# A vision tower on eight cores: the first attention pair weighed earlier, the value bias stored four times, the last partial sums added by TensorE

**Profile.** The page is one execution under the profiler, slowest core; times in us unless marked ns, Lnnn a source line. Parts: engine busy times, 40 slices in busy tenths (PEclk is TensorE's granted clock), DMA queues, the critical chain, the costliest instruction groups (busy, mean ns, idle before and its releaser), DMA issues. The chain is left out here.

```text
span 625.4 us, 10243 instructions; the slowest of 8 cores (620.6 to 625.4 us)
## 1 busy us (share of the span) xinstructions
PE 597.4 (96%) x3568; PEld 423.1 (68%) x3568; DVE 460.7 (74%) x744; ACT 429.1 (69%) x551; POOL 317.5 (51%) x542
## 2 busy tenths in 40 slices
PE   8878999999999999999999999999998999999897
PEld 3346777888877777877777787777775444666653
DVE  2876879867777677877778978887996766650845
ACT  5774677677777777677676676676656777688632
POOL 1455657864553760981682286077165105370545
PEclk9998999999999999999999999999999999999999
DMA  8200002000000000000000000000014000027054
GB/s 165 41 0 2 1 1 22 2 1 0 2 1 1 1 1 1 0 2 1 1 1 0 1 1 1 2 1 1 1 30 99 3 1 2 2 40 145 0 104 94
DMA packets 9234, 12.03 MB, mean 19 GB/s; under 512 B 4458, under 2 KB 5290, under 8 KB 9162
## 3 DMA queue, kind: packets, MB, share of 16 engines
q1 hardware_dynamic: 7968, 11.04, 8.8%
q0 software_dynamic: 784, 0.34, 0.5%
q10 hardware_dynamic: 432, 0.00, 0.0%
HBM read 11.42 MB, written 0.29 MB: 19 GB/s over the span
## 5 line engine op out<-in xcount | busy, mean ns | idle before, releaser
L1240 ACT ACTIVATE ga.attn<-at.banks 128x1024 f32<-128x1024 f32 x128 | 131.7, 1029 | 116.9 <-PE at.banks L917 101.9
L1558 DVE TENSOR_TENSOR over.attn_lo<-ga.attn,ga.attn_hi 128x1024 fp32r<-128x1024 f32 x128 | 165.5, 1293 | 4.2
L1586 DVE TENSOR_REDUCE at.peaks<-at.banks 128x1 f32<-128x512 f32 x144 | 95.7, 686 | 60.3 <-PE at.banks L980 43.8
L1242 ACT ACTIVATE ga.attn<-ga.attn 128x1024 f32<-128x1024 f32 x128 | 136.1, 1063 | 4.1
L915 PE MATMUL at.banks<-ga.qhi,ga.khi 128*128 128x512 f32 x256 | 109.1, 426 | 0.9 <-DVE ga.klo L1544 0.8
L929 PE MATMUL at.banks<-ga.attn_hi,ga.Vhi 128*128 128x512 f32 x256 | 108.5, 424 | 1.1 <-DVE ga.attn_hi L1554 1.1
L917 PE MATMUL at.banks<-ga.qhi,ga.klo 128*128 128x512 f32 x256 | 101.7, 397 | 0.0
L916 PE MATMUL at.banks<-ga.qlo,ga.khi 128*128 128x512 f32 x256 | 101.3, 396 | 0.0
L930 PE MATMUL at.banks<-ga.attn_hi,ga.Vlo 128*128 128x512 f32 x256 | 101.2, 395 | 0.0
L1554 DVE CAST ga.attn_hi<-ga.attn 128x1024 fp32r<-128x1024 f32 x128 | 96.6, 755 | 6.2 <-ACT ga.attn L1242 5.9
L933 PE MATMUL at.banks<-over.attn_lo,ga.Vhi 128*128 128x512 f32 x256 | 79.9, 393 | 0.1
(11 more groups left out here) (273 smaller groups left out, 889.2 us busy)
## 6 DMA issues: line engine op xcount, KB each, us to landing
tok.x<-x SPq DMA_DIRECT2D x8, 256.0 KB, 7.6
over.spread<-routed SPq DMA_DIRECT2D x12, 160.0 KB, 5.7
over.spread<-routed SPq DMA_DIRECT2D x6, 256.0 KB, 6.1
over.spread<-routed SPq DMA_DIRECT2D x4, 224.0 KB
over.w1raw<-w SPq DMA_DIRECT2D x2, 340.0 KB, 4.8
over.w3raw<-w SPq DMA_DIRECT2D x2, 340.0 KB, 6.7
over.spread<-routed SPq DMA_DIRECT2D x10, 64.0 KB
over.down<-w SPq DMA_DIRECT2D x1, 576.0 KB, 7.8
```

What stands on the lines that cost most here:

```text
L1240: act.activation(attn[:, i % SLOTS, :], both, ACT.Relu).then_inc(relu_made, 1)
L1242: act.activation(attn[:, i % SLOTS, :], attn[:, i % SLOTS, :], ACT.Square).then_inc(squared, 1)
L1558: dve.tensor_tensor(attn_lo[:, i % SLOTS, :], attn[:, i % SLOTS, :], attn_hi[:, i % SLOTS, :].bitcast(F32), ALU.subtract).then_inc(lo_made, 1)
L1586: dve.tensor_reduce(peaks[:, h, c:c + 1], bank(step), AX.X, ALU.max).then_inc(taken_by_dve, 1)
```

**Old kernel.**

| | us |
|---|---|
| median of 3 runs | 626.19 (625.21 to 627.35) |
| the profiled execution, its own time | 627.18 |
| its span, slowest core (all cores 620.6 to 625.4) | 625.4 |
| TensorE busy | 597.4 (96%) |
| VectorE busy | 460.7 (74%) |
| ScalarE busy | 429.1 (69%) |
| GpSimd busy | 317.5 (51%) |

**Task.**

```python
h = tok(x)                                    # 64 channels, 4096 tokens of each image
# gated attention unit (H = 128, S = 128)
uv = silu(layernorm_rms(h) @ W_uv + b_uv)
u, v, base = uv[:, :H], uv[:, H:2*H], uv[:, 2*H:]
q, k = base * gamma[0] + beta[0], base * gamma[1] + beta[1]
attn = square(relu(q @ k.T / sqrt(S)))
h = h + (u * (attn @ v)) @ W_o + b_o
# causal attention (4 heads), then a mixture of 8 experts, two of them taken
x = x + causal_attention(rmsnorm(x)) @ wo.T
for e in range(8):
    out = out + weights[:, e:e+1] * ((silu(flat @ w1[e].T) * (flat @ w3[e].T)) @ w2[e].T)
return h + (x + out)
```

**Change tried.** Three things are changed. The plan weighs pair 0 ahead of the scores of pair 4, the moments of the last eight tiles and the last scales; `value` of chunk 1 goes ahead of `key_rest` of chunk 2, and `value` of chunk 2 from the jobs of pair 1 to those of pair 2, its `rest` from pair 2 to pair 3. The bias of the values is stored four times side by side, so that its product reads a plain row instead of one repeated by a zero stride. In the experts, TensorE multiplies the copied partial sums by `folded` (two stacked identities of 64), which transposes and adds them in one product; the copy is done in two halves, and VectorE adds once instead of twice.

```diff
+        chain.ready()
+        chain.then(pool.tensor_copy(bv[:, GH:CT * GH].rearrange("p (t c) -> p t c", c=GH), bcast(bv[:, 0:GH], 1, CT - 1)))
...
-        ("turn_h", 3), ("key_high", 2), ("moments", 3), ("key_rest", 2), ("value", 1), ("value_high", 1), ("rows", 3), ("scales", 2),
-        ("split", 4)]
+        ("turn_h", 3), ("key_high", 2), ("value", 1), ("value_high", 1), ("key_rest", 2), ("rows", 3), ("weigh", 0),
+        ("scores", 4), ("moments", 3), ("scales", 2), ("split", 4)]
...
-    jobs[2].append(("rows", 4))
+    jobs[2] += [("value", 2), ("value_high", 2), ("rows", 4)]
...
-    for c in range(2, CHUNKS):
+    jobs[3].append(("rest", 2))
+    for c in range(3, CHUNKS):
         jobs[2 * c - 3] += [("value", c), ("value_high", c)]
         jobs[2 * c - 2].append(("rest", c))
...
-        pairs = [[("weigh", t)], [("scores", t + AHEAD)] if t + AHEAD < ALL_PAIRS else []]
+        pairs = [[("weigh", t)] if t else [], [("scores", t + AHEAD)] if 0 < t < ALL_PAIRS - AHEAD else []]
...
-                pe.matmul(out.rearrange("p (t c) -> p t c", c=GH), parts.ones[:], bcast(parts.bv[:], 1, CT), start=True, stop=False,
-                          skip_group_check=True)
+                pe.matmul(out, parts.ones[:], bv[:], start=True, stop=False, skip_group_check=True)
...
+            pool.tensor_tensor(folded[:], ident[:, 0:C], ident[:, C:2 * C], ALU.add).then_inc(folded_made, 1)
...
             def turn_y(n):
                 turn_free(("y", n))
-                pe.wait_ge(yT_made, n + 1)
+                pe.wait_ge(folded_made, 1)
                 for t in range(CT):
-                    last = pe.transpose(pT[:, t * P:(t + 1) * P], yT[:, n, t * P:(t + 1) * P], ident[:])
+                    if t % 2 == 0:
+                        pe.wait_ge(yT_made, 2 * n + t // 2 + 1)
+                    last = pe.matmul(pT[:, t * C:(t + 1) * C], yT[:, n, t * P:(t + 1) * P], folded[:], start=True, stop=True)
...
-                act.activation(yT[:, n, :], pY[:, n, :], ACT.Copy).then_inc(yT_made, 1)
+                for half in (slice(0, CH // 2), slice(CH // 2, CH)):
+                    act.activation(yT[:, n, half], pY[:, n, half], ACT.Copy).then_inc(yT_made, 1)
...
-                chain.then(dve.tensor_tensor(result[:, tiles, :], y[:, :, 0:C], X3[:, tiles, :], ALU.add))
-                chain.ready()
-                chain.then(dve.tensor_tensor(result[:, tiles, :], y[:, :, C:2 * C], result[:, tiles, :], ALU.add))
+                chain.then(dve.tensor_tensor(result[:, tiles, :], y, X3[:, tiles, :], ALU.add))
```

More of the change, by code:

```diff
@@ L174, in __init__, with make @@
         self.ones = m.sb("ones", [C, P], F32R)
-        self.bv = m.sb("bv", [C, GH], F32R)
+        self.bv = None
         self.ident = m.sb("ident", [P, P], BF16)
-    def make(self, pool, chain, weights, zeros, scratch, made):
+    def make(self, pool, chain, weights, zeros, scratch, bv, made):
         weights.wait(pool, "uv")
@@ L188, in make @@
         chain.then(pool.tensor_copy(self.ones[:], scratch[0:C, :]))
-        chain.then(pool.tensor_copy(self.bv[:], zeros[:]))
+        chain.then(pool.tensor_copy(bv[:, 0:GH], zeros[:]))
         chain.ready()
-        chain.then(pool.tensor_copy(self.bv[0:1, :], weights["bv"][0:1, :]))
+        chain.then(pool.tensor_copy(bv[0:1, 0:GH], weights["bv"][0:1, :]))
         chain.then(pool.tensor_copy(zeros[32:33, :].bitcast(F32R), weights["bv"][32:33, :]))
         chain.ready()
-        chain.then(pool.tensor_tensor(self.bv[32:33, :], weights["bv"][32:33, :], zeros[32:33, :], ALU.subtract))
+        chain.then(pool.tensor_tensor(bv[32:33, 0:GH], weights["bv"][32:33, :], zeros[32:33, :], ALU.subtract))
+        chain.ready()
+        chain.then(pool.tensor_copy(bv[:, GH:CT * GH].rearrange("p (t c) -> p t c", c=GH), bcast(bv[:, 0:GH], 1, CT - 1)))
         chain.ready()
@@ L682, in attentions @@
             idle = g.sb("idle", [P, CH], BF16)
+            bv = g.sb("bv", [C, CT * GH], F32R)
             scratch = g.sb("scratch", [P, P])
@@ L1347, in _ @@
             chain = Chain(pool, pool_chain)
-            parts.make(pool, chain, weights, zeros, scratch, gated_parts)
+            parts.make(pool, chain, weights, zeros, scratch, bv, gated_parts)
             def constant_rows():
@@ L1755, in experts @@
         result = m.sb("result", [P, OWN, C])
+        folded = m.sb("folded", [P, C])
         pA = m.ps("pA", [P, A_BANKS, 512])
@@ L1779, in experts @@
         yT_made = m.sem("yT_made")
+        folded_made = m.sem("folded_made")
         out_made = m.sem("out_made")
@@ L1995, in finish @@
             def finish(n):
+                y = pT[:, 0:CT * C].rearrange("p (t c) -> p t c", c=C)
                 tiles = slice(n * CT, (n + 1) * CT)
-                y = pT[:].rearrange("p (t c) -> p t c", c=2 * C)
                 wait_ready(dve, ("y", n))
                 dve.wait_ge(x3_added, 1)
-                chain.then(dve.tensor_tensor(result[:, tiles, :], y[:, :, 0:C], X3[:, tiles, :], ALU.add))
-                chain.ready()
-                chain.then(dve.tensor_tensor(result[:, tiles, :], y[:, :, C:2 * C], result[:, tiles, :], ALU.add))
+                chain.then(dve.tensor_tensor(result[:, tiles, :], y, X3[:, tiles, :], ALU.add))
                 chain.ready()
```

**Forecast.** TensorE was taken to bound the kernel, hardly waiting after the opening. Opening 0.8, value bias 0.1 and end 0.4 gave 1.3 us, from 626.2 to 624.9 us; the forecast was 624.8 us, range 622.6 to 626.9.

**After the run.** New time over old: 1.0032, so close to no change.

| | before | after |
|---|---|---|
| median, 15 runs each | 626.64 us (625.21 to 627.98) | 628.48 us (627.71 to 630.06) |
| profiled execution, its own time | 627.18 | 627.71 |
| its span, slowest core (all cores) | 625.4 (620.6 to 625.4) | 625.8 (621.8 to 625.8) |
| TensorE busy | 597.4 | 602.3 |

The ratio is 1.0032 (95% interval 1.0022 to 1.0043): 1.8 us slower by the medians, where 1.4 us less was forecast.

A forecast was written before the change was run, and what follows sets the result against it.

The forecast's parts named there:

- The clock will sag much as before, since TensorE still waits for the same chain.: Opening: clock granted at 0.66 from 61 to 66 us before was to sag much the same after the change.
- the strongest way to the other side: Opening: broken-up waits hold the clock low some 5 us longer after chunk 4's rows, scales later; 628 us; slower given 0.09.
- Scores of pair 6 ahead of chunk 4's keys, 1.4 us; net gain 0.8 us.: Opening: six products of about 0.23 us go ahead of chunk 4's base, 1.4 us; net gain 0.8 us.
- The chain to chunk 4's rows starts 0.6 us later.: Opening: moments now run after chunk 3's rows, so the chain through VectorE's scales and GpSimd's split starts about 0.6 us later.
- What is won in the opening should last.: After the opening TensorE hardly waits, so time won there should last; no size of its own.
- The value bias gains 0 to 0.2 us, its slot is set by the change to 64 rows.: Value bias product without broadcast read: gain 0 to 0.2 us; 0.37 us idle put down to the change from 128 to 64 rows.
- The end gains 0.4 us, the turn in the middle is even.: Experts: one addition (0.42 us) leaves the last chain, split copy costs about 0.15 us; gain 0.4 us, first half's turn about even.
- The sum.: Whole kernel: 0.8 + 0.1 + 0.4 = 1.3 us gained, from 626.2 to 624.9 us.

**Why the prediction was wrong.**

The main cause: the new order broke TensorE's long waits in the opening into many short ones, and behind them its clock stayed at the half level for 10.2 to 13.7 us on five of the eight cores of the profiled execution. Before, it had been low for 6.8 us on each core behind 44 us, and half or all of that fell ahead of the rows of chunk 4, where it cost nothing: the cores with all of it there took 67.9 us from the transposes of chunk 3 to the first product of the gated output, and so did every core of the kernel before when its waits were filled with extra products. With extra products put into the waits of the changed kernel, all eight cores kept the full clock behind 44 us and the kernel took 626.5 us instead of 628.5, level with the kernel before (ratio 0.9996, 0.9984 to 1.0007).

It is not the whole loss. On average the slowest core's span grew by 1.4 us, from 625.1 (the kernel before in the comparison runs) to 626.5, and the time outside it by 0.4, from 1.8 to 2.25. The last product's new form makes every core of the changed kernel about 0.3 us later (0.5 lost in the experts, 0.2 won at the end), so an estimate from these figures leaves 1.1 us to the opening. Taking the new order out again gave back little: with the old order in the changed kernel the ratio was 1.0025 (1.0012 to 1.0039), and the new order alone in the kernel before gave 1.0011 (0.9997 to 1.0025). The first of these had the short low stretches of before, but its experts were 0.35 us longer still than the changed kernel's.

Point by point:

- *"The clock will sag much as before, since TensorE still waits for the same chain."* This step failed. It counted the waits that end last and not how little TensorE does between 52 and 62 us: it waits four or five times there, and from 52 to 58 it is busy for 3.41 of 6 us on the slowest core and 2.6 to 3.0 on the other four with a long low stretch. Before, it was busy without a break from 52 to 58. Little work is not enough to explain it, though: the three cores without a long stretch were busy for 2.6 to 2.9 us there too, and what set them apart in the record is a low stretch of 3.4 us near 26 us. In all 15 executions 32% of the cores of the changed kernel had a mean clock under 0.989, with spans of 626.0 us on average; those at 0.9945 or more took 622.7. Under 0.989 lay 28% with the new order alone, 5% with the old order put back, 5 to 7% of the kernel before, and none with the waits filled. The profiles say the same: with the new order and no filling 12 of 24 cores had a low stretch of 10.2 or 13.7 us, with the old order one of 40. With eight cores, and the slowest of them measured, one such core is enough. The prediction named this as the strongest way to the other side, at 628 us; the mechanism came, and on the slowest core of the profile the clock was low for 9.5 us from the start of chunk 4's keys on, where it had been 3.4. That the time came so near 628.5 is in part luck, as some 0.7 us of the loss came from elsewhere.
- *Scores of pair 6 ahead of chunk 4's keys, 1.4 us; net gain 0.8 us.* The move came about, but even cores that kept the full clock gained nothing: 68.2 us from the transposes of chunk 3 to the first output product, against 67.9 for the better cores of before. The low part of chunk 2's values had moved one pair later in the same edit, which the sum left out; ScalarE waited 3.34 us for it, and TensorE 0.37 and 0.53 us further on. With that one job put back, the cores at full clock took 66.8 us, 1.1 us less than before: the net gain is there on them. The time was 628.8 us (ratio 1.0021, 1.0008 to 1.0034), as the five slowest cores had the half clock.
- *The chain to chunk 4's rows starts 0.6 us later.* By less: GpSimd's split of chunk 4 began 7.75 us after the transposes of chunk 3 instead of 7.49, and chunk 4's keys 17.8 us after them instead of 17.6.
- *What is won in the opening should last.* This held, for the loss: from the first output product to the first product of the experts every core of both kernels took 468.2 to 468.9 us.
- *The value bias gains 0 to 0.2 us, its slot is set by the change to 64 rows.* The size was right: 0.36 us idle ahead of its weight load, against 0.37; alone in the kernel before, the layout gave a ratio of 1.0005 (0.9988 to 1.0022). That the change of rows is the reason was not tried.
- *The end gains 0.4 us, the turn in the middle is even.* Both terms were mis-sized. The end gained 0.2 us (2.06 us from the copy to the last addition, against 2.29); of the forecast 0.4 the addition less the cost of the split copy accounts for 0.27, and the rest, TensorE's earlier start, was given no price. The turn in the middle cost 0.4 us (1.50 us between the products around it, against 1.12), since the full fp32 product shows two passes for each tile and a transpose one. Not in the sum at all: 0.1 us as GpSimd makes the folded identity while VectorE starts the experts' chain. Alone the new last product was even in the time, ratio 1.0001 (0.9988 to 1.0015), though its cores were about 0.65 us later in the trace.
- *The sum.* Its terms give 624.9 us; the forecast time of 624.8 is 0.1 lower without a term for it.

What stays open: why the clock stayed low for so long on some cores and not on others with as little work; the pause of 0.3 us before the experts' last products, which came and went with changes that do not touch it; and the time outside the cores' spans. It was 1.8 to 1.9 us above the slowest span in every comparison run of before, and 1.8 to 3.0 us (mean 2.25) in the changed kernel. The longer times came with the new last product, alone too (mean 2.05), but also with the filled kernel before, which does not have it (2.08). The bias and the new last product together without the new order were measured once, at 1.0025 (1.0012 to 1.0039), and each alone gave nothing that can be told from noise; whether the two add up is not known.

**What to carry to other kernels.**

A wait that TensorE spends idle can be paid twice, once as the wait and once as products at the half clock behind it; the second price is nothing where another wait absorbs it. When work is pulled forward past a wait whose end doesn't move, look at what is left to do until that end: here a stretch that was half empty cost more on five of eight cores than two clean gaps had. On several cores this comes out differently from core to core, so read the clock on each of them, not the page of the slowest alone, and where the work can't fill the stretch, try products whose result is overwritten. An edit that is even in the time can still cost in the trace: compare the length of the same stage on the cores where nothing disturbs it.

**What the runs showed of the hardware.**

The granted clock has two levels in the records of the profiled executions, and the low stretches of the opening are all 3.4, 6.8, 10.2 or 13.7 us long. Products of 512 columns start every 0.23 us at the upper level and every 0.43 us at the lower one. The same program fell into different patterns on different cores of one execution, and a core that had gone low near 26 us, in the tokens, mostly had no long stretch at 58 us with the new order (none of three such cores of the changed kernel; one of seven with the new order alone). The Trainium skill, "TensorE: Matmul & The Clock Gate", Part 1, says that the throttled state is the default and that activity releases it; by that rule extra products can shorten the time, and the changed kernel with its waits filled agrees: the mean clock of its cores rose from 0.991 to 0.998, and the kernel took 626.5 us instead of 628.5.

A product in full fp32 with 64 columns runs in two passes: 32 products of the gated output leave 64 rows in the trace, and the four products that replaced the transposes of the last turn leave eight, where four transposes leave four. The small VectorE instruction that opens the experts' chain took 0.29 to 0.30 us on all eight cores of the changed kernel, where a GpSimd instruction now runs beside it, and 0.17 before.
